# Attention with gated heads: biases moved into the final sums, three PSUM banks for the first unit's maxima, another place for the late weights, and maxima in one rounded part

## The edit

The gated biases are no longer added to the base in unit 0. They become the first pair of matmuls in each final sum, with the gates and their low parts laid out anew, and the base is stored before the units begin. Unit 0 now computes unit 1's maxima in three banks rather than two. The fetch of the output weights in unit 14 stands behind that unit's transfers for the denominators, and the first half of the base is read after unit 15's transfers. The row maxima are reduced once, into a tile that is turned directly and rounded when it is copied; the sign is in the matrix that subtracts them. Left out of the diff are the declarations of tiles and semaphores that only follow from it.

```diff
@@ -73,13 +73,13 @@
-        max_ones = sb("max_ones", [P, P], F32R)
+        minus = sb("minus", [P, P], F32R)
         max_rows = [sb(f"max_rows{s}", [P, HALF], F32R) for s in range(2)]
...
-        bo_st = sb("bo_st", [P, QUAD, C], F32R)
+        bo_st = sb("bo_st", [P, 2, C], F32R)
         gate_st = sb("gate_st", [P, G // QUAD, P], F32R)
@@ -89,8 +89,7 @@
-        max_parts = sb("max_parts", [P, NH, 2, NT // 2], F32R)
-        neg_max = sb("neg_max", [2 * NT, P], F32R)
+        max_turn = sb("max_turn", [NT, P], F32R)
@@ -167,7 +166,7 @@
-            if v < 2:
+            if v == 0:
                 return unit_half(psM, m % 2)
@@ -381,8 +378,8 @@
                 for g in range(NH):
-                    sp.dma_start(max_rows[v % 2][g * DH:g * DH + 2, :].bitcast(F32).rearrange("a (t p) -> a t p", p=P),
-                                 neg_max[g * NT:(g + 1) * NT, :].bitcast(F32)).then_inc(max_set, 16)
+                    sp.dma_start(max_rows[v % 2][g * DH:g * DH + 1, :].bitcast(F32).rearrange("a (t p) -> a t p", p=P),
+                                 max_turn[g * NT // 2:(g + 1) * NT // 2, :].bitcast(F32)).then_inc(max_set, 16)
@@ -399,11 +396,10 @@
             sp.wait_ge(bo_cleared, 1)
-            for half in range(2):
-                for j in range(QUAD):
-                    for part in range(2):
-                        row = half * DH + (2 * j + part) * H
-                        sp.dma_start(bo_raw[row:row + H, j, :], bo2).then_inc(bo_landed, 16)
+            for j in range(2):
+                for block in range(P // (2 * H)):
+                    row = (2 * block + j) * H
+                    sp.dma_start(bo_raw[row:row + H, j, :], bo2).then_inc(bo_landed, 16)
             fetch_wqk(1)
@@ -419,15 +415,11 @@
             fetch_v(1)
+            sp.wait_ge(x1_done, NT // 2)
+            sp.wait_ge(x1b_done, G - NT // 2)
+            sp.dma_start(base_d, x_sb[:, :, :]).then_inc(base_stored, 16)
             sp.wait_ge(gate_stored, 16)
             for u in range(U):
-                if u == U - 2:
-
-                    sp.wait_ge(qk_done, NH * U)
-                    for part in range(2):
-                        sp.dma_start(wo_raw[part * DH:(part + 1) * DH, :, :], wo2.rearrange("h d c -> d h c")).then_inc(wo_landed, 16)
-                    sp.wait_ge(base_stored, 16)
-                    sp.dma_start(base0[:, :, :], base_d[:, 0:NT, :]).then_inc(base_fetched, 16)
                 if u:
@@ -436,6 +428,11 @@
                     spread(u - 1)
+                if u == U - 2:
+
+                    sp.wait_ge(qk_done, NH * U)
+                    for part in range(2):
+                        sp.dma_start(wo_raw[part * DH:(part + 1) * DH, :, :], wo2.rearrange("h d c -> d h c")).then_inc(wo_landed, 16)
                 if u + 2 < U:
@@ -444,10 +441,8 @@
                         copy_k_lo(u + 2, half)
-                if u == 0:
-
-                    sp.wait_ge(base_done, G // 2)
-                    sp.dma_start(base_d, x_sb[:, :, :]).then_inc(base_stored, 16)
+            sp.wait_ge(base_stored, 16)
+            sp.dma_start(base0[:, :, :], base_d[:, 0:NT, :]).then_inc(base_fetched, 16)
             sp.wait_ge(wo_hi_done, 4)
@@ -479,10 +474,10 @@
                 nc.gpsimd.memset(max_rows[s][:, :].bitcast(F32), 0.0).then_inc(ones_set, 1)
-            nc.gpsimd.memset(max_ones[:, :].bitcast(F32), 0.0).then_inc(ones_set, 1)
+            nc.gpsimd.memset(minus[:, :].bitcast(F32), 0.0).then_inc(ones_set, 1)
             pool.wait_ge(ones_set, 3)
             for g in range(NH):
-                nc.gpsimd.memset(max_ones[g * DH:g * DH + 2, :].bitcast(F32), 1.0).then_inc(ones_set, 1)
+                nc.gpsimd.memset(minus[g * DH:g * DH + 1, :].bitcast(F32), -1.0).then_inc(ones_set, 1)
@@ -534,8 +529,10 @@
             pool.wait_ge(bo_split, 1)
-            nc.gpsimd.tensor_tensor(bo_st[DH:P, :, :], bo_raw[DH:P, :, :], bo_st[DH:P, :, :], ALU.subtract).then_inc(bo_split, 1)
-            pool.wait_ge(bo_split, 2)
+            for half in range(2):
+                low = slice(half * DH + DH // 2, (half + 1) * DH)
+                nc.gpsimd.tensor_tensor(bo_st[low, :, :], bo_raw[low, :, :], bo_st[low, :, :], ALU.subtract).then_inc(bo_split, 1)
+            pool.wait_ge(bo_split, 3)
             for g in range(NT // 2, G):
@@ -555,6 +552,7 @@
             pool.wait_ge(wqk_split, 4)
+            pool.wait_ge(gate_stored, 16)
             for u in range(U - 1):
@@ -582,7 +580,7 @@
                     act.wait_ge(max_set, 32 * v)
-                act.copy(neg_max[:, :], psM[0:2 * NT, 0:P]).then_inc(max_kept, 1)
+                act.copy(max_turn[:, :], psM[0:NT, 0:P]).then_inc(max_kept, 1)
@@ -914,18 +912,13 @@
-            def split_max(v):
+            def join_max(v):
                 dve.wait_ge(max_found, NH * NT * (v + 1))
-                dve.reduce_max(top_max[:, :, :], row_max[:, :, :, :], AX.X).then_inc(max_split, 1)
-                dve.wait_ge(max_split, 3 * v + 1)
                 if v:
                     dve.wait_ge(max_turned, v)
-                dve.tensor_scalar(max_parts[:, :, 0, :], top_max[:, :, :], -1.0, None, ALU.mult).then_inc(max_split, 1)
-                dve.wait_ge(max_split, 3 * v + 2)
-                dve.scalar_tensor_tensor(out=max_parts[:, :, 1, :], in0=top_max[:, :, :], scalar=-1.0, in1=max_parts[:, :, 0, :],
-                                         op0=ALU.mult, op1=ALU.subtract).then_inc(max_split, 1)
+                dve.reduce_max(top_max[:, :, :], row_max[:, :, :, :], AX.X).then_inc(max_joined, 1)
@@ -967,7 +960,7 @@
             keep_lo(1, 1)
-            split_max(0)
+            join_max(0)
@@ -975,14 +968,23 @@
-            dve.tensor_tensor(g_unit[:, :].rearrange("p (h g) -> p g h", h=H), g_rank[:, :, :], g_sig[:, :, :], ALU.mult).then_inc(gate_step, 1)
+            dve.tensor_tensor(g_sig[:, :, :], g_rank[:, :, :], g_sig[:, :, :], ALU.mult).then_inc(gate_step, 1)
             dve.wait_ge(gate_step, 5)
-            gates4 = g_unit[:, :].rearrange("p (h q j) -> p q j h", h=H, j=QUAD)
-            for twice in range(2):
-                dve.tensor_copy(g_parts[:, :, twice, :, 0, :], gates4).then_inc(gate_step, 1)
-            dve.wait_ge(gate_step, 7)
-            for twice in range(2):
-                dve.tensor_tensor(g_parts[:, :, twice, :, 1, :], gates4, g_parts[:, :, twice, :, 0, :], ALU.subtract).then_inc(gate_step, 1)
+            dve.tensor_copy(g_unit[:, :].rearrange("p (h g) -> p g h", h=H), g_sig[:, :, :]).then_inc(gate_step, 1)
+
+            def gates_of(half):
+                return g_sig[:, :, :].rearrange("p (b f t j) h -> p f b t (j h)", b=B, f=2, j=2)[:, half]
+
+            def parts_of(half, twice, part):
+                return g_parts[:, :, half, twice, part, :, :].rearrange("p (b t) j h -> p b t (j h)", b=B)
+
+            for half in range(2):
+                for twice in range(2):
+                    dve.tensor_copy(parts_of(half, twice, 0), gates_of(half)).then_inc(gate_step, 1)
+            dve.wait_ge(gate_step, 10)
+            for half in range(2):
+                for twice in range(2):
+                    dve.tensor_tensor(parts_of(half, twice, 1), gates_of(half), parts_of(half, twice, 0), ALU.subtract).then_inc(gate_step, 1)
             def split_wo(n):
@@ -1011,12 +1013,6 @@
                 dve.tensor_tensor(o_lo[:, b, h, :], o_raw[:, w % 2, :], o_hi[:, b, h, :], ALU.subtract).then_inc(o_done, 1)
-
-            def add_bias(r):
-
-                dve.wait_ge(bias_done, r + 1)
-                two = x_sb[:, 2 * r:2 * r + 2, :]
-                dve.tensor_tensor(two, unit_half(psO, 1).rearrange("p (g c) -> p g c", c=C), two, ALU.add).then_inc(base_done, 1)
@@ -1031,20 +1027,14 @@
-            BIAS_AT = (4, 6, 8, 10, 12, 14)
             for u in range(U - 1):
                     find_max(u + 1, m)
-                    if u == 0 and m in BIAS_AT:
-                        add_bias(BIAS_AT.index(m))
                     if m == 3 and u > 1:
...
                         weigh(u - 1)
-                split_max(u + 1)
-                if u == 0:
-                    add_bias(6)
-                    add_bias(7)
+                join_max(u + 1)
                 for half in range(NH):
@@ -1201,16 +1191,20 @@
-                if p == 0:
-                    if v:
-                        pe.wait_ge(max_kept, v)
-                    if v != 1:
-                        pe.wait_ge(lo_kept, NH * (v + 1) if v == 0 else NH * v + 1)
-                elif v < 2:
-                    pe.wait_ge(max_found, NH * NT * v + 2 * p)
+                if v == 0:
+                    if p == 0:
+                        pe.wait_ge(lo_kept, NH)
+                    else:
+                        pe.wait_ge(max_found, 2 * p)
+                elif p == 0:
+                    pe.wait_ge(max_kept, v)
+                    if v >= 2:
+                        pe.wait_ge(lo_kept, NH * v + 1)
                 else:
                         pe.wait_ge(lo_kept, NH * (v + 1))
```

(56 more changed lines are left out.)

## The computation

```python
# x: (2, 1024, 256), ctx_1024: (2, 64, 256)
def _L0_xattn_ref(x1, x2, x3, Wq, bq, Wk, bk, Wv, bv):
    q = jnp.einsum('bsc,dc->bsd', x1, Wq) + bq
    k = jnp.einsum('bsc,dc->bsd', x2, Wk) + bk
    v = jnp.einsum('bsc,dc->bsd', x3, Wv) + bv
    attn = jax.nn.softmax(jnp.einsum('bqd,bkd->bqk', q, k), axis=-1)
    return jnp.einsum('bqk,bkd->bqd', attn, v)

def _L0_ffn_ref(x, Wq, Wkv, Ws, Wo, bo):      # H, DH, TOPK = 8, 64, 3
    s = jax.nn.sigmoid(x @ Ws)
    vals, idx = jax.lax.top_k(s, TOPK)
    scores = jnp.zeros_like(s).at[bi, ti, idx].set(vals)   # a gate per token and head
    q = (x @ Wq).reshape(b, t, H, DH).transpose(0, 2, 1, 3)
    kv = (x @ Wkv).reshape(b, t, 2, H, DH).transpose(2, 0, 3, 1, 4)
    attn = softmax(einsum('bhid,bhjd->bhij', q * DH ** -0.5, kv[0]), axis=-1)
    out = jnp.einsum('bhij,bhjd->bhid', attn, kv[1])
    proj = jnp.einsum('bhtd,hde->bhte', out, Wo) + bo[None, :, None, :]
    return jnp.einsum('bhte,bth->bte', proj, scores)

x = x + _L0_xattn_ref(_layernorm(x), ctx_1024, ctx_1024, ...)
x = x + _L0_ffn_ref(_layernorm(x), ...)
```

## Where the time went without the edit

| | before |
|---|---|
| median of 3 runs | 470.06 us (469.69 to 470.36) |
| the profiled execution | 473.17 us, span 471.3 us |
| TensorE busy | 443.0 us (94%) |
| VectorE busy | 321.1 us (68%) |
| ScalarE busy | 213.1 us (45%) |
| GpSimd busy | 301.6 us (64%) |
| 104 to 112 us: TensorE busy, granted clock | 4.37 of 8 us, 0.93 |
| 112 to 120 us: the same | 7.22 of 8 us, 0.64 |
| 407 to 428 us: the same | 16.30 of 21 us, 0.92 |
| mean granted clock of the execution | 0.975 |

### Its profile

How to read it: one execution, slowest core, us unless ns; L and a number is a source line. 1 busy time by engine, 2 the same in 40 slices (tenths; PEclk the granted TensorE clock), 3 DMA queues, 4 the chain that set the end, 5 groups by cost and what they waited for, 6 DMA issues and landing times.

```text
span 471.3 us, 7610 instructions
## 1 busy us (share of the span) xinstructions
PE 443.0 (94%) x2873; PEld 267.9 (57%) x2873; DVE 321.1 (68%) x558; ACT 213.1 (45%) x303; POOL 301.6 (64%) x166
## 2 busy tenths in 40 slices
PE   7888998986999999999999999999999999969997
PEld 6776665644555555555555555555555555524596
DVE  4666677556567778767679666787676696685532
ACT  2335662522545355555545454455455453536300
POOL 3372314574398969869896989698698969680000
PEclk9778999997999999999999999999999999989999
DMA  8700423610622212221222122122212121800332
GB/s 279 238 9 1 134 75 84 203 43 1 225 56 65 56 47 69 63 47 45 48 62 52 60 67 58 45 60 62 48 47 46 55 58 48 203 23 3 112 115 90
DMA packets 30438, 36.55 MB, mean 78 GB/s; under 512 B 13377, under 2 KB 20034, under 8 KB 30018
## 3 DMA queue, kind: packets, MB, share of 16 engines
q1 hardware_dynamic: 28000, 31.15, 23.6%
q0 software_dynamic: 1152, 4.19, 2.9%
q10 hardware_dynamic: 1250, 0.72, 0.5%
HBM read 18.95 MB, written 8.52 MB: 58 GB/s over the span
## 4 chain that ended last, share of the span: by engine, by line
PE 81%; DVE 8%; DMA 5%; ACT 3%; issue 2%; SPq 1%; DVEq 0%; ACTq 0%
PE psO L1367 22%; PE psS L1340 16%; PE psM L1216 7%; PE psM L1191 6%; PE psS L1351 5%; PE psO L1191 5%; PE psO L1216 3%; PE psS L1242 3%; DMA xnT<-in_x_t_dram 3%; DVE row_max L915 3%; PE psS L1391 2%; PE psO L1381 2%; PE psM L1121 1%; PE psM L1391 1%; DMA den<-den_sb 1%
## 5 line engine op out<-in xcount | busy, mean ns | idle before, releaser
L511 POOL TENSOR_TENSOR acc<-acc,prob 128x1024 f32<-128x1024 f32 x90 | 218.4, 2427 | 16.1 <-ACT prob L732 3.5
L732 ACT ACTIVATE prob<-psS 128x1024 f32<-128x1024 f32 x128 | 131.4, 1027 | 108.6 <-PE psS L1351 108.6
L915 DVE TENSOR_REDUCE row_max<-psM 128x1 f32<-128x512 f32 x186 | 123.1, 685 | 69.7 <-PE psM L1216 37.4
L1367 PE MATMUL psO<-prob,v_raw 128*64 128x512 f32 x512 | 118.6, 606 | 0.0
L1367 PEld LDWEIGHTS psO<-prob,v_raw 128*64 128x64 f32 x512 | 34.3, 138 | 66.7 <-issue 60.8
L511 POOL TENSOR_TENSOR acc<-prob 128x1024 f32<-128x1024 f32 x15 | 35.9, 2391 | 49.9 <-ACT prob L732 49.9
L1351 PE MATMUL psS<-max_rows,max_ones 64*128 64x512 f32 x256 | 51.3, 389 | 0.0
L1340 PE MATMUL psS<-qk_hi 64*128 64x512 f32 x128 | 50.5, 395 | 0.4 <-ACT prob L732 0.4
L1340 PE MATMUL psS<-qk_hi,k_hi 64*128 64x512 f32 x128 | 50.5, 395 | 0.0
L1216 PE MATMUL psM<-k_hi,qk_hi 64*128 64x512 f32 x100 | 49.7, 497 | 0.6 <-DVE row_max L915 0.4
L1340 PE MATMUL psS<-qk_hi,k_lo 64*128 64x512 f32 x128 | 50.0, 391 | 0.0
(11 more groups left out here) (190 smaller groups left out, 779.7 us busy)
## 6 DMA issues: line engine op xcount, KB each, us to landing
k_hi<-qk_hi SPq DMA_DIRECT2D x32, 128.0 KB, 2.2
k_lo<-qk_lo SPq DMA_DIRECT2D x32, 128.0 KB, 2.3
v_d<-xnT POOLq DMA_DIRECT2D x8, 512.0 KB, 3.8
v_raw<-v_d SPq DMA_DIRECT2D x16, 256.0 KB, 2.9
wide<-weight_d SPq DMA_DIRECT2D x32, 128.0 KB, 2.8
x_sb<-in_x_dram SPq DMA_DIRECT2D x4, 512.0 KB, 8.1
xnT<-in_x_t_dram SPq DMA_DIRECT2D x2, 1024.0 KB, 11.7
base_d<-x_sb SPq DMA_DIRECT2D x1, 2048.0 KB, 6.8
```

The source lines that it names most:

```text
L511: nc.gpsimd.tensor_tensor(acc[:, u % 2, :], *ins, ALU.add).then_inc(sum_done, 1)
L732: act.activation(prob[:, s % NPB, :], psS[:, s % 2, :], ACT.Exp, scale=SCALE).then_inc(exp_done, 1)
L915: dve.reduce_max(row_max[:, g, tile, half:half + 1], max_bank(v, m), AX.X).then_inc(max_found, 1)
L1367: mm = pe.matmul(unit_half(psO, 0)[rows(half), :], v_raw[u % NS][:, t, :], unit_half(prob[:, (NT * u + t) % NPB, :], half), start=(t == 0) ...
```

## Expected

TensorE was taken to bound the kernel from unit 0 on. 470.1 - 13.5 (unit 0) - 5.2 (unit 14) + 0.9 (bias matmuls) + 0.3 (base read late) = 452.6 us, range 449.5 to 457.0.

## Timing with the edit

Change in run time: -3.8%.

The changed kernel takes 452.20 us (median of four executions), the kernel before 469.88 us beside it: ratio 0.962, 95% interval 0.9595 to 0.9644. One of the four executions was in a slower state, at 458.51 us, and the ratio leaves it out. The traced execution took 452.63 us, with a span of 450.9 us. The forecast was 452.6 us with a range of 449.5 to 457.0.

What follows compares the result with a forecast made beforehand.

Steps and rivals of the forecast that it cites:

- The main cause: unit 0: Unit 0: removing the bias adds and their matmuls and giving three banks brings 34.5 us to 21.0, 13.5 us less.
- GpSimd would be in time for unit 1: Unit 0: GpSimd's sums end near 109 us, still ahead of unit 1's denominators.
- Unit 14: Unit 14 goes from 25.2 us to 20 us, 5.2 us less.
- with the weights behind the unit's own transfers: Unit 14: loading weights later ends the denominators' 5.46 us transfer holding up VectorE; the unit then takes 20 us.
- there only: Joining the maxima in one instruction helps in unit 14 only; no separate size given.
- Steady units: A steady unit takes 21.48 us with TensorE full; joining the maxima is hidden there.
- Bias pairs: Final sums: two bias matmuls in each of eight pairs; 14 on the path at 0.062 us each cost 0.9 us.
- Reading the base late: Both halves of the base are read just before the first final add; 0.3 us allowed.
- the strongest way to the other side: Another stall left in unit 0 drops TensorE's clock for two units, costing some 20 us, ending at 472; slower 0.02.

Runs made afterwards that it cites:

- the mixtures: Changed kernel with two banks, early loads, split maxima, or all three restored: 457.82, 456.27, 456.58, 460.94 us; kernel before with only loads moved: 469.27 us.

## Looking back

### Why the prediction held, and where its reasons did not

**The main cause: unit 0 (right).** The prediction put 13.5 us on unit 0, by comparing it with a steady unit of the same trace; it lost 13.65, from 34.46 to 20.81 us, of 20.4 us between the two traced spans, and the medians are 469.88 and 452.20 us. Before, a bias matmul and a VectorE add stood between two reductions of each tile, and with two banks TensorE could not run ahead of VectorE. The two halves were taken apart on the chip: with the biases in the final sums and two banks, unit 0 took 24.9 us, and it took the same with nothing of the change but the moved biases. So taking the bias step out of unit 0 brought 9.5 us, and the third bank 4.1. The 9.5 hold the waits on the adds (6.0 us, 3.3 of them once, while a split of the maxima took 2.18 us on VectorE), the bias matmuls, and the lower clock behind them: granted 0.64 from 112 to 120 us, where the two projections took 2.56 and 2.18 us, and 1.60 and 1.40 a unit later.

**GpSimd would be in time for unit 1 (right).** Its sums of unit 0 ended at 107.1 us and the denominators' matmuls began at 108.78, without a wait.

**Unit 14 (size near, cause wrong).** The prediction took 5.2 us off unit 14 and gave them to the late weights: with 2 MB ahead of the denominators in the queue their transfer took 5.46 us, and that held VectorE up. The step that failed is "with the weights behind the unit's own transfers". With the loads put back at the head of the unit in the changed kernel, the transfer took 4.8 us and unit 14 stayed at 19.3 us; with the loads alone moved in the kernel before, no change could be told (ratio 0.9972, 0.9921 to 1.0022, so at most 3.7 us less). Of the 5.96 us between the two traces 5.7 are three things:

- 2.2 us of wait in the unit's middle came from a coincidence. A VectorE product of two small SBUF tensors became ready 0.35 us after GpSimd had begun an instruction of 2.36 us, and ended with it, after 2.03 us. In a second trace of the same kernel it was ready 0.3 us ahead of the next GpSimd instruction, took 0.18 us, and the wait was not there. The long transfer is the other half of it: issued 6.0 us into the unit both times, it took 5.46 us in the first trace and 4.8 in the second. Of four traces with the loads early, only the first had the product behind that edge. As far as these traces show, the early loads cost time only then.
- About 1.8 us was the split of the maxima in front of the turn (a wait of 2.5 us, now 0.7). With the split alone put back in the changed kernel, the wait was 1.8 us. The other 0.7 us of the first trace are again GpSimd's: the first instruction of the split took 1.60 us there, to the end of a GpSimd instruction, and 0.91 to 0.94 in unit 14 of the other traces that have it.
- 1.7 us was the clock, granted 0.79 from 420 to 428 us: the value tiles behind that wait took 5.28 us, and 3.58 at the full clock.

The prediction named the joined maxima as a help "there only", which is right, but gave them no share of their own; where the coincidence is absent they bring 2.9 us of unit 14 (22.1 to 22.2 down to 19.2), wait and clock together, or 1.2 where the clock stayed up (20.4 us with the moved biases alone). That is the mis-sized term.

The trace agrees here with the Trainium skill, "SBUF — State Buffer", section "SBUF: two separate sides": VectorE's second read interface is shared with GpSimd as an exclusive lock for a whole instruction, for a VectorE instruction with two SBUF inputs or in a 2-port mode. The product had two SBUF inputs and took 0.18 to 2.03 us beside GpSimd's instructions; in units 1 to 13 of the first trace it ended each time 0.02 to 0.04 us after one of them, and it took 0.17 us where GpSimd did nothing. By the section "Who interferes with whom" of the same page `tensor_reduce` never contends on this chip; the joined maxima are one such instruction, and its 16 executions took 0.16 to 0.17 us each.

**Steady units (right).** Units 1 to 13 took 279.4 to 279.6 us in all eight traces, of both kernels and of the mixtures, whatever the form of the maxima.

**What is added (sum right, one place wrong).** Bias pairs: forecast 0.9 us, measured 0.12 us each in the chain, 0.8 us of tail. Reading the base late was given 0.3 us and cost TensorE nothing that can be seen. Instead 0.6 us came up in unit 15, where TensorE waited 0.6 us for GpSimd's sums of the now shorter unit 14.

**The whole (right, in part by luck).** The sum of 452.6 us against 452.2 rests on one trace of the kernel before that had the coincidence, and it took what was lost in that trace, an execution of 473.17 us, off a median of 470.1. From unit 0 on the two traces differ by 18.1 us and the medians by 17.7, near the forecast 17.5, though the two traced spans differ by 20.4, of which 2.3 lie ahead of unit 0. A second trace of the kernel before, without the coincidence, took 467.16 us, and on two further chips its executions lay between 466.3 and 473.1 us with medians of 467.1 and 471.75. Against a trace like the second the same reasoning would have found 3 us less to take from unit 14. What the clock would do behind unit 0, the strongest way to the other side, came out well: 1.00 from there on.

Open: why the clock fell behind a 1.8 us wait in three traces and not in a fourth, with the same wait at the same place. The start of unit 0, which moves by up to 4.7 us from one execution to the next, goes with the granted clock from 12 to 40 us: 1.00 where it began at 84.77 us, 0.76 where it began at 88.22 to 89.43. Whether that is the whole of it, and why the clock differs there between executions, is open too.

### What to carry to other kernels

Price a disturbed stage by a steady one of the same trace: that gave 13.5 us for 13.65. But before an unusually long instruction or transfer is made the cause, look whether the wait is left when it alone is put back or when the same kernel is traced twice; a small VectorE instruction on SBUF operands beside long GpSimd instructions is worth up to one of their lengths, by chance. And a stall of 2 us can cost as much again in TensorE's clock, so count the matmuls behind it too.

### What the runs showed of the hardware

- VectorE instructions on only 8 or 16 elements a partition, with their operands in SBUF, ended with GpSimd's instructions: 2.03 us for 64 x 16 (end 415.18, GpSimd's end 415.16), and 2.18 us for the second part of the maxima in unit 0 (109.94 to 112.12 us, beside a GpSimd instruction from 109.76 that took 2.34). The product took 0.17 us where GpSimd did nothing. A reduction of the same maxima took 0.17 us throughout, beside GpSimd too.
- The granted clock was 0.79 over 8 us behind a TensorE wait of 1.8 us in the second trace of the kernel before, and 1.00 behind the same wait with the bias alone moved.
- The 4 KB transfer of the denominators behind 2 MB in the same queue landed 4.8 to 5.5 us after its issue, and without them 1.8 us after it.
- TensorE's granted clock in the first 40 us differs between executions of one kernel: 0.82 and 1.00 from 12 to 40 us in the two traces of the kernel before, which reached unit 0 at 87.54 and 84.77 us.
